# Causal masking of attention moved from TensorE to GpSimd, with the group sums one head later

## The edit

In a diagonal quad with `qt > 0` (without the lower half of the last head) the mask matmuls are left out. GpSimd waits for the quad's exponentials, sets the elements behind the diagonal to zero by two `affine_select`s in place, and TensorE's products wait for that instead of for ScalarE. GpSimd's list is put in another order: the copy of the values and the group sums of head h-1 now stand at the start of head h, and the two side sums of a head stand behind its first two selects.

```diff
--- before.py
+++ after.py
@@ -882,6 +882,7 @@
                 s_ready, exp_done, pv_done = sem("s_ready"), sem("exp_done"), sem("pv_done")
                 o_copied = sem("o_copied")
                 m_ready, m_done, m_chain = sem("m_ready"), sem("m_done"), sem("m_chain")
+                selected = sem("selected")
                 negm_copied, negm_loaded = sem("negm_copied"), sem("negm_loaded")
                 den_loaded, den_turned, rden_stored = sem("den_loaded"), sem("den_turned"), sem("rden_stored")
                 den_rows = sb("den_rows", [NCH * (H - 1), CH], scope=scope)
@@ -963,6 +964,16 @@
                         return [(g, 0, CH) for g in range(4)]
                     return [(0, 0, CH), (1, 0, 3 * P), (2, 0, 2 * P), (2, 2 * P, P)]
 
+                def selected_by_pool(h, u):
+                    qt, b = QUADS[u]
+                    return b == qt and qt > 0 and not (isinstance(h, int) and h == H - 1 and qt < NCH // 2)
+                def selects_before(h, u):
+                    return (NCH - 1) * h + NCH - 1 - QUADS[u][0]
 
                 widths = [[sum(w for n, _, w in places(u) if n == m) for m in range(places(u)[3][0] + 1)] for u in range(NQ)]
                 first_unit = [sum(len(w) for w in widths[:u]) for u in range(NQ + 1)]
@@ -1100,19 +1111,34 @@
                         after(pool.tensor_tensor(side[:, cols, :].rearrange("p b d -> p (b d)"), yg[0][:], yg[1][:], ALU.add))
                         assert at_step[0] == SIDE_STEPS
 
-                    def step(h, j, i, last=False):
-                        side_sum(2 * h)
-                        if not last:
-
-                            pool.wait_ge(pv_done, START + NQ * h + NQ + CREDIT)
-                            pool.tensor_copy(vh[j][:, :, 0:VW], v_all[:, bass.ds(h + 2, 1)].rearrange("p h b d -> p (h b) d")).then_inc(v_ready, 1)
-                        side_sum(2 * h + 1)
-                        if last and h == H - 1:
-                            sum_groups(pool, o_stored, o_summed, h, 2, slice(S // 2, S))
-                        else:
-                            sum_groups(pool, o_stored, o_summed, h, 4, slice(0, S))
-
-                    heads(pool, step)
+                    def select(h, u):
+                        wait_apart(pool, "pool", exp_done, START + NU * h + first_unit[u + 1] + RING)
+                        triangles = [(m, col, w) for m, col, w in places(u)]
+                        firsts = [m for m, col, _ in triangles if col == 0]
+                        assert firsts == [0, 1, 2] and triangles[3] == (2, 2 * P, P)
+                        for part in (probs[u % 2][:, 0:3, 0:P], probs[u % 2][:, 2:3, 2 * P:3 * P]):
+                            ins = pool.affine_select(out=part, in_=part, pattern=[[0, part.shape[1]], [1, P]], compare_op=ALU.is_ge,
+                                                     fill=0.0, base=0, channel_multiplier=-1)
+                        ins.then_inc(selected, 1)
+                    def step(h, j, g, i):
+                        if not (isinstance(h, int) and h == 0):
+                            if g is not None:
+                                pool.wait_ge(pv_done, START + NQ * (h - 1) + NQ + CREDIT)
+                                pool.tensor_copy(vh[1 - j][:, :, 0:VW], v_all[:, bass.ds(h + 1, 1)].rearrange("p h b d -> p (h b) d")).then_inc(v_ready, 1)
+                            sum_groups(pool, o_stored, o_summed, h - 1, 4, slice(0, S))
+                        sides = [2 * h, 2 * h + 1]
+                        for u in range(NQ):
+                            if selected_by_pool(h, u):
+                                select(h, u)
+                                if sides:
+                                    side_sum(sides.pop(0))
+                    passes(pool, step)
+                    sum_groups(pool, o_stored, o_summed, H - 1, 2, slice(S // 2, S))
 
                 @block.vector
                 def _(dve):
@@ -1272,10 +1298,11 @@
                             unit_group[0] = take_group()
                         r = unit_group[0]
                         rows = slice(r, r + AUG)
+                        masked = b == qt and not selected_by_pool(h, u)
                         ins = pe.matmul(out_at[:, col:col + w], ka[j][rows, kb * P:(kb + 1) * P],
-                                        qa[j][rows, (qt + 1) * CH - w:(qt + 1) * CH], start=True, stop=b < qt,
+                                        qa[j][rows, (qt + 1) * CH - w:(qt + 1) * CH], start=True, stop=not masked,
                                         tile_position=(r, 0))
-                        if b == qt:
+                        if masked:
                             m = P if w < CH or g == 0 else (g + 1) * P
                             ins = add_mask(out_at[:, col:col + m], maskT, r, slice(4 * P - m, 4 * P))
                         if col + w == widths[u][places(u)[g][0]]:
@@ -1285,7 +1312,10 @@
 
                         qt, b = QUADS[u]
 
-                        pe.wait_ge(exp_done, START + NU * h + first_unit[u + 1] + RING)
+                        if selected_by_pool(h, u):
+                            pe.wait_ge(selected, START + selects_before(h, u) + 1)
+                        else:
+                            pe.wait_ge(exp_done, START + NU * h + first_unit[u + 1] + RING)
                         if b == 0:
 
                             pe.wait_ge(o_copied, START + NCH * h + NCH - 1 - qt)

```

## The program it belongs to

```python
xn = _layernorm(x)
q, k, v = split(xn @ c_attn_w + c_attn_b)           # 16 heads, 4096 tokens, width 16
scores = jnp.einsum('bhqd,bhkd->bhqk', q, k) / jnp.sqrt(jnp.float32(hd))
scores = jnp.where(causal[None, None], scores, mask_value)
attn = jax.nn.softmax(scores, axis=-1)
...
out = jnp.einsum('bhqk,bhkd->bhqd', attn, v)
out = out.transpose(0, 2, 1, 3).reshape(B, S, D) @ c_proj_w + c_proj_b
x = x + out + ffn(xn)                               # 8 experts, top 2
```

## Where the time went without the edit

| | |
|---|---|
| time, median of 3 runs | 2381.52 us (2376.04 to 2384.55) |
| the profiled execution: its time, its span | 2375.79 us, 2374.0 us |
| busy over the span: PE (TensorE) | 2097.7 us, 88% |
| VectorE, ScalarE, GpSimd | 1557.3, 1323.2, 571.2 us |
| attention, 1010 to 2270 us: PE, VectorE, ScalarE, GpSimd | 1157.8, 1101.8, 989.0, 294.4 of 1260 us |
| granted TensorE clock in that stretch | 0.98 |

### Profiler output for the unedited kernel

The page is one execution under the profiler, slowest core; times in us unless marked ns, Lnnn a source line. Parts: engine busy times, 40 slices in busy tenths (PEclk is TensorE's granted clock), DMA queues, the critical chain, the costliest instruction groups (busy, mean ns, idle before and its releaser), DMA issues. The chain is left out here.

```text
span 2374.0 us, 54252 instructions
## 1 busy us (share of the span) xinstructions
PE 2097.7 (88%) x15763; PEld 1096.1 (46%) x15764; DVE 1557.3 (66%) x2893; ACT 1323.2 (56%) x2547; POOL 571.2 (24%) x746
## 2 busy tenths in 40 slices
PE   6574999999993999989989999889899999999985
PEld 5224999999993233333333333333333333333324
DVE  7521222222220998988988989889889898898703
ACT  1241111111110077877877878778778778787880
POOL 1372222222223001130220321311312213114121
PEclk9787999999996589999999999999999999999998
DMA  9593111111111002222221221222211212212244
GB/s 327 106 134 63 36 35 35 38 38 35 35 35 41 28 17 60 53 64 63 46 71 51 60 69 42 70 59 54 64 63 45 68 58 57 66 44 71 49 161 118
DMA packets 106228, 156.24 MB, mean 66 GB/s; under 512 B 20600, under 2 KB 60086, under 8 KB 105734
## 3 DMA queue, kind: packets, MB, share of 16 engines
q1 hardware_dynamic: 82758, 113.47, 16.4%
q0 software_dynamic: 18656, 35.31, 7.5%
q10 hardware_dynamic: 4576, 4.47, 0.5%
HBM read 92.70 MB, written 73.34 MB: 70 GB/s over the span
## 5 line engine op out<-in xcount | busy, mean ns | idle before, releaser
L1129 DVE TENSOR_REDUCE mxp<-psM 128x1 f32<-128x512 f32 (+2 forms) x2304 | 1311.0, 638 | 187.5 <-PE psM L1242 106.1
L1205 ACT ACTIVATE probs<-psS 128x512 f32<-128x512 f32 (+1 forms) x2192 | 1119.1, 598 | 375.9 <-PE psS L1275 351.1
L1275 PE MATMUL psS<-qa,ka 50*128 50x512 f16 (+3 forms) x2304 | 684.2, 373 | 83.6 <-ACT probs L1205 58.2
L1255 PE MATMUL psM<-ka,qa 48*128 48x512 f16 (+2 forms) x2304 | 681.8, 380 | 72.9 <-DMA ka<-qk_scratch 36.3
L1297 PE MATMUL psO<-probs,vh 128*32 128x512 f32 (+2 forms) x5056 | 594.3, 550 | 0.7 <-ACT probs L1205 0.7
L1275 PEld LDWEIGHTS psS<-qa,ka 50*128 50x128 f16 x2304 | 175.1, 94 | 539.4 <-ACT probs L1205 474.4
L1255 PEld LDWEIGHTS psM<-ka,qa 48*128 48x128 f16 x2304 | 190.5, 94 | 334.8 <-DVE mxp L1129 251.2
L823 PEld LDWEIGHTS psH<-xgT,w_now 128*128 128x128 f32 x2272 | 266.6, 193 | 3.6
L823 PE MATMUL psH<-xgT,w_now 128*128 128x128 f32 x2272 | 266.9, 276 | 0.0
L760 DVE COPY xgT<-psX 128x256 f32<-128x256 f32 x71 | 30.2, 425 | 351.1 <-PE psX L811 351.1
L1108 POOL COPY vh<-v_all 128x544 f32 x14 | 9.4, 669 | 800.5 <-PE psO L1297 800.5
(11 more groups left out here) (142 smaller groups left out, 1194.4 us busy)
## 6 DMA issues: line engine op xcount, KB each, us to landing
o_scratch<-oT SPq DMA_DIRECT2D x128, 256.0 KB, 3.9
w_sb<-w SPq DMA_DIRECT2D x16, 1024.0 KB, 9.7
o_scratch<-o_scratch POOLq DMA_DIRECT2D x45, 256.0 KB, 4.1
y_scratch<-wv SPq DMA_DIRECT2D x71, 128.0 KB, 1.7
qa<-qk_scratch SPq DMA_DIRECT2D x116, 64.0 KB
ka<-qk_scratch SPq DMA_DIRECT2D x116, 64.0 KB
w_sb<-x SPq DMA_DIRECT2D x8, 512.0 KB, 6.1
xn_scratch<-w_sb ACTq DMA_DIRECT2D x8, 512.0 KB, 7.2
```

The source lines that it names most:

```text
L1129: dve.tensor_reduce(mxp[:, i, c:c + 1], psM[:, slot, 0:tile_width(tile)], AX, ALU.max).then_inc(m_done, 1)
L1205: act.activation(probs[u % 2][:, m, 0:w], psS[:, n % RING, 0:w], ACT.Exp).then_inc(exp_done, 1)
L1255: ins = pe.matmul(psM[:, slot, 0:w], qa[jg][rows, i * P:(i + 1) * P], ka[jg][rows, c * CH:c * CH + w], start=True, stop=not diagonal, tile ...
L1275: ins = pe.matmul(out_at[:, col:col + w], ka[j][rows, kb * P:(kb + 1) * P], qa[j][rows, (qt + 1) * CH - w:(qt + 1) * CH], start=True, stop ...
```

## Expected

Attention was taken as bound by TensorE in step with ScalarE, each queue in order. 2381.5 - 45 (masks) + 50 (selects) + 112 (waits) = 2498 us; predicted 2495 us, range 2435 to 2545.

## Measured

Run time went up by 3.7%.

| | before | after |
|---|---|---|
| time, median | 2378.78 us (4 runs) | 2466.69 us (4 runs, 2464.14 to 2467.02) |
| ratio, 95% interval | | 1.0367 (1.0338 to 1.0396) |
| profiled execution: time, span | 2375.79, 2374.0 us | 2467.02, 2465.4 us |
| granted TensorE clock over the span | 0.942 | 0.908 |

The kernel is 88 us slower. The page of the changed kernel first: busy time by engine, the row of the granted clock in 40 slices, the exponentials, the products, the selects, and the landing of the output's store.

A forecast was written before the change was run, and what follows sets the result against it.

The forecast's parts named there:

- the first diagonal quad of a head waits for GpSimd's queue: Start of a head: previous head's group sums stand before the first select, which would end near 1519.3; products stall 8.7 us.
- 15 x 7.5 = 112 us: First diagonal quad of fifteen heads: stall of 8.7 us, one microsecond perhaps recovered, none made up later; about 112 us.
- The masks: 45 us: Diagonal quads: 872 mask matmuls removed, about 110 us busy, much of it overlapped; 45 us credited in all.
- 0.4 us for eight matmuls: Each of 109 diagonal quads: gain credited for removing its eight mask matmuls, 0.4 us per quad.
- the 50 us for exposed selects: Link between exponentials and products in diagonal quads: some 0.5 us per quad shows, about 50 us, cancelling the masks' gain.
- the 0.8 to 1.9 us of the estimate: A diagonal quad's two selects on GpSimd: 0.8 to 1.9 us, estimated from its copy (0.67 us) and scalar multiply (0.93 us).

## Afterwards

### Why the prediction came out nearly right, and which steps did not

**The main cause: the first diagonal quad of a head waits for GpSimd's queue. Predicted, and shown.** A quad is one step of a head's attention, a query tile of 512 against four key blocks, and the first diagonal one is the eighth of 36. The prediction said that the group sums of the previous head, now ahead of the first select, would hold it back, and with it the products and every engine. In one head of the trace TensorE stands 7.56 us until the select is done. With the masks kept on TensorE, no select at all and only the wait left, the kernel took 2451 us for 2380 us before. With the sums moved behind the first select it took 2381 us for the changed kernel's 2467 us and 2379 us before. With the store of the sums' input issued ahead of eight loads it took 2409 us. The Trainium skill, page "PSUM — Partial Sum Buffer", section "Engine vs sequencer instructions", calls GpSimd's queue a strict FIFO; the trace agrees, since the select starts at 1544.21, behind a third round issued at 1539.48, though its data was ready at 1535.17.

**Its size: 15 x 7.5 = 112 us was too much.** The prediction charged fifteen heads with what it read in one. Counting quads and heads from 0, quad 8 (the one behind the first diagonal quad, from its first exponential to that of the next) takes 10.5 us on average in the odd heads 1 to 13, for 2.7 us before, as that reading would have it, but 6.0 us in the even heads 2 to 14. The first select ends 28 to 30 us into each of these heads, while the diagonal quad begins 18.5 us into an odd head and 22.2 us into an even one, as it did before, so some 4 us of the wait were time that the even heads had lost anyway. Over heads 1 to 14 quad 8 grew by 5.5 us, and in the last head, whose sums begin 5.2 us into it and not some 12 us, by only 0.7 us.

**The masks: 45 us was about three to four times too much.** Masks left out with nothing in their place gave 11 us by the medians (2369 for 2380 us) and 1.1 us a head, some 16 us, by the traces. The prediction took 0.4 us for eight matmuls from their busy time; a diagonal quad became 0.23 us shorter, and part of that came back in the next quad. TensorE was busy, but its busy time did not set the pace of a quad; an ordinary quad takes 2.39 us with masks or without.

**The selects: the 50 us for exposed selects, 0.5 us in each of 109 diagonal quads, are not there.** The two take 0.76 us together, below the 0.8 to 1.9 us of the estimate. With all selects kept and GpSimd's other work fitted between them the kernel took 2373 us, 4 us from the 2369 us of the masks left out, a difference within the intervals, and in the traces a head took 91.9 us with them and 92.2 us with neither masks nor selects. This error and that of the masks cancelled in the sum, which was luck.

**Left out: the clock.** The prediction had no term for it. Behind the waits in the middle of the kernel a scores matmul takes 0.60 us instead of 0.39 us for some 4 us, and quad 9, which runs in part at that clock, takes 3.57 us instead of 2.40 us: 1.2 us x 14 = 16 us. In the last head the clock stayed at 1.2 GHz for 89 us, and its quads took 111.2 us instead of 82.5 us; 8 us of that came back behind it. The Trainium skill, page "TensorE: Matmul & The Clock Gate", section "HAM oscillation — how this bites in real kernels", describes waits after which the next piece of work starts at the low clock; the traces agree for the middle heads (granted clock 0.58 in the 8 us that hold the wait, 1.00 again from 1556 on).

**The account.** In the traces, heads 0 to 14 take 74.5 us more, which is the waits and their clock less 1.1 us a head for the masks; the last head with what follows it takes 28.7 - 7.7 = 21 us more; attention begins 4 us earlier. The forecast of 2495 us was 28 us high, from errors that partly offset one another: -45 us for the masks where 11 (timed) to 16 us (1.1 us x 14 in the traces) came, +50 us for exposed selects where 4 us (timed) to nothing (in the traces) came, +112 us for the waits where 90 came (6.46 us x 14 in quads 8 and 9, against the kernel with the masks left out), and nothing for the 21 us of the last head.

**Open.** What brings the clock down in the last head, which with what follows it makes 21 of the 91 us between the traces, is not settled. It fell in the changed kernel behind a wait of ScalarE of 0.67 us; with the store issued ahead of the loads, behind a quad that took 5.78 us for 2.40 us; with the sums moved behind the first select, behind a quad of 6.99 us and for three quads (3.5 to 3.7 us each); but also for 34 us with GpSimd's other work fitted between the selects, where no wait of TensorE for a select was over 1.2 us. It did not fall there with the masks kept in that head, nor in the one profile with masks left out and no select, and with the masks kept everywhere and only the wait left it fell for two quads alone. Each of these is one execution, and executions of one kernel differ: with the masks out and no select they ran from 2356 us at a granted clock of 0.935 to 2378 us at 0.922. So the slow stretch may belong to the execution as much as to the selects. The last head is also the only one in which no row maxima of a next head run beside the quads; whether that matters, no run shows. Why the end behind the last quad is 8 us shorter after a slow last head was not tried either.

### What to carry to other kernels

Before a helper engine is given a link in the critical chain, lay its whole queue in time against the chain: the operation cost 0.76 us here, and what stood ahead of it in order cost about 90 us with the clock it took along; the same operations in another order made the kernel 0.4% faster than before. Check the wait in more than one iteration, since alternate ones differed here by a factor of two, by what each had already lost ahead of it. And price the removal of work from a busy engine by the period of a step with and without it, not by its busy time.

### What the runs showed of the hardware that was not expected

- In the last head the granted clock stayed at 0.50 for 89 us although TensorE was busy 83.11 us of them, more than the 50.28 of 61 us that it was busy over the same quads at 1.00. The Trainium skill, page "TensorE: Matmul & The Clock Gate", section "What's actually happening", lets sustained activity bring the full clock back; here matmuls that were busy for 93% of the stretch did not, nor did 31.67 busy us of 34 us at 0.51 in the kernel with GpSimd's other work fitted between the selects, and the measurement decides.
- GpSimd's `affine_select` in place on 384 and 128 float elements per partition took 0.52 and 0.28 us, less than its multiply of 256 elements by a per-partition scalar (0.93 us).
